# Latent attention: transposes and value products of a tile alternate on TensorE

## Chip, cores and metric

One core of a Trainium2 chip runs the whole program. The metric is device time in microseconds, first to last, of one execution; shown are the median and the ends of several. TensorE multiplies into PSUM, ScalarE and VectorE read PSUM, GpSimd works on SBUF only, SyncE issues the DMAs here.

## What is computed

Four blocks in a row on x (4 batches x 512 tokens x 512): masked attention, a quantized gated feed-forward, latent attention, and routed experts. The change touches the latent attention alone:

```python
q_hk = (hidden_q @ Wq.T).reshape(b, s, H, K)
q_big = jnp.einsum('bshk,hkq->bshq', q_hk, w_kc_q)
q_r = jnp.einsum('bshq,hqr->bhsr', q_big, W_qr)
k_r = jnp.einsum('bld,hdr->bhlr', kv_rope, W_kr)
scores = jnp.einsum('bhsr,bhlr->bhsl', q_r, k_r)
attn = jax.nn.softmax(scores, axis=-1)
ctx_c = jnp.einsum('bhsl,bld->bhsd', attn, kv_rope)
ctx_lat = jnp.einsum('bhsd,hkd->bshk', ctx_c, w_kc_kv)
out = ctx_lat.reshape(b, s, H * K) @ Wo.T
```

There are 4 batches, 16 heads and 512 queries and keys, so 4 x 16 x 4 = 256 tiles of 128 queries by 512 keys.

## The kernel before, in words

`stage_latent_attention` (from L1052) is written engine by engine, with semaphores; the order on each engine is the order of the code. Products keep float32 accuracy by splitting a number into a high part (the copy) and a low part (what the copy left, by a subtraction), and adding the products high-high, high-low and low-high; the high part is ScalarE's copy, the low part VectorE's subtraction.

A tile is a `unit(n, j)`: `iterations` (L1123) runs 32 of them (eight heads) as one pass, first pass unrolled, the middle ones in a hardware loop, the last unrolled with a tail. Each engine has its own `unit`. A pair of heads is eight units, two heads of four tiles. For tile j the engines do this:

- TensorE: two score products into `ps_s` (L1286), for tile j.
- VectorE: the row maximum, negated (L1422). ScalarE: the exponential with row sums (L1378). VectorE: the reciprocal of the sums (L1414), in its `unit` of the next tile. GpSimd: the multiply with it (L1251), into `prob`.
- TensorE, two units later (`TURN_LAG` 2): four transposes of 128x128 into `ps_p` (L1293). ScalarE copies them into the high part of `pT` (L1373), VectorE makes the low part (L1426).
- TensorE, six units later (`PV_LAG` 6): three value products into `ps_c` (L1306). One unit takes 128 of the 512 keys for all 512 queries of its head, so the first of a head's four needs all four tiles of that head turned, copied and subtracted. This is the wait on `pT_lo` at L1301, in the units with j % 4 = 2.
- ScalarE and VectorE keep a head's result as `cT` (L1385, L1432), in units with j % 4 = 2.
- TensorE, from 23 units later (`OUT_LAG`): twelve output products for each tile of four heads, four of them in each of three units out of four (L1321; none with j % 4 = 3). VectorE adds them to `acc` (L1439).
- For the next pair: query products (L1270, three in the unit with j % 8 = 2, nine in that with 3), kept by ScalarE (L1351) and VectorE (L1399) in the unit with 4; key products (L1261) at the end of the unit with 7, kept by L1358 and L1403 in the next; SyncE moves the keys.

In one unit ScalarE does, in this order: the copy of the tile turned (L1373, waits for `turned`), the exponential of tile j (L1378), `cT`, then keys or queries. VectorE: the reciprocal of tile j - 1, the maximum of tile j, the `pT` subtraction, `cT`, `acc`, then keys or queries. TensorE: scores, transposes, value products, output products, then query or key products. `turned` counts up with the fourth transpose, by

```python
for c in range(TPB):
    ins = pe.transpose(ps_p[:, at % 2, c * P:(c + 1) * P], prob[:, at % 4, c * P:(c + 1) * P], ident[:])
ins.then_inc(turned, 1)
```

and the transposes wait for GpSimd's multiply (`normed`, L1290) and for VectorE to have read the half of `ps_p` that they overwrite (L1291).

Of the kernel before, what the change touches and what calls it, by code (L numbers as in the profile page):

```python
# [7 lines left out]
P = 128  # L8
# [3 lines left out]
TPB = S // P  # L12
# [47 lines left out]
def after(eng, sem, value):  # L60

    if not isinstance(value, int) or value > 0:
        eng.wait_ge(sem, value)
# [689 lines left out]
H = 16  # L753
# [298 lines left out]
def stage_latent_attention(nc, sem, d, scr, x_out, ident, out_w):  # L1052
# [12 lines left out]
    UNITS, HEADS, ITERS = 32, 8, B * H // 8  # L1065
    TURN_LAG, PV_LAG, OUT_LAG = 2, 6, 23
    QUAD = 4
    with ExitStack() as ctx:
# [5 lines left out]
        kv = sb("l_kv", [P, 2, TPB, DC], F32R)  # L1074
# [3 lines left out]
        prob = sb("l_prob", [P, 4, S])  # L1078
        pT = sb("l_pT", [P, 2, 2, TPB, S], F32R)
# [6 lines left out]
        ps_p = ps("l_psp", [P, 2, S])  # L1086
        ps_qk = ps("l_psqk", [P, S])
        ps_c = ps("l_psc", [P, 2, S])
# [5 lines left out]
        kv_loaded = [sem(f"l_kv_loaded{c}") for c in range(TPB)]  # L1094
        pv_mm = sem("l_pv_mm")
# [13 lines left out]
        normed = sem("l_normed")  # L1109
        turned = sem("l_turned")  # L1110
        pT_hi = sem("l_pT_hi")
        pT_lo = sem("l_pT_lo")
        c_hi = sem("l_c_hi")
        c_lo = sem("l_c_lo")
# [8 lines left out]
        def iterations(eng, unit, tail):  # L1123
            for j in range(UNITS):
                unit(0, j)
            with eng.Fori(1, ITERS - 1) as n:
                for j in range(UNITS):
                    unit(n, j)
            for j in range(UNITS):
                unit(ITERS - 1, j)  # L1130
            for j in range(UNITS, UNITS + tail):
                unit(ITERS - 1, j)

        def lagged(n, j, lag):

            at = j - lag
            if isinstance(n, int) and n == 0 and at < 0:
                return None
            if at >= UNITS:
                return None  # L1140
            return at

        def next_pair(n, j):

            if j >= UNITS or (isinstance(n, int) and n == ITERS - 1 and j >= UNITS - 8):
                return None
            return n * 4 + j // 8 + 1, (j // 8 + 1) % 2
# [5 lines left out]
        def out_step(n, j):  # L1153
            at = j - OUT_LAG
            if isinstance(n, int) and n == 0 and at < 0:
                return None
            quad, i = at // 16, at % 16
            if isinstance(n, int) and n == ITERS - 1 and quad > 1:
                return None
            return quad, i // 4, i % 4  # L1160
# [93 lines left out]
        @block.tensor  # L1254
        def _(pe):
            def keys(p, slot):
                after(pe, q_lo, 2 * p)
                pe.wait_ge(w_loaded[slot], 32 * (p // 2 + 1))
                pe.wait_ge(kvT_loaded, 16 * (p // HP + 1))
                for m, (x, y) in enumerate(((0, 0), (0, 1), (1, 0))):  # L1260
                    ins = pe.matmul(ps_qk[:], kr_w[:, slot, x, :], kvT[:, y, :], start=(m == 0), stop=(m == 2))  # L1261
                ins.then_inc(k_mm, 1)

            def queries(p, slot, c):

                if c == 0:
                    pe.wait_ge(k_lo, p + 1)
                pe.wait_ge(xT_loaded[c], 16 * (p // HP + 1))
                for m, (x, y) in enumerate(((0, 0), (0, 1), (1, 0))):
                    ins = pe.matmul(ps_qk[:], a_w[:, slot, x, c, :], xT[:, c, y, :], start=(c == 0 and m == 0), stop=(c == KC - 1 and m == 2))  # L1270
                if c == KC - 1:
                    ins.then_inc(q_mm, 1)

            def unit(n, j):
                u = UNITS * n + j
                if j < UNITS:

                    pair, h, t = j // 8, j // 4 % 2, j % 4
                    if t == 0:
                        p = 4 * n + pair  # L1280
                        pe.wait_ge(q_lo, 2 * p + h + 1)
                        if h == 0:
                            pe.wait_ge(k_moved[pair % 2], 64 * (p // 2 + 1))
                    after(pe, exp_done, u - 1)
                    for x in range(2):
                        ins = pe.matmul(ps_s[:, j % 2, :], q_st[:, pair % 2, h, t * P:(t + 1) * P], k_st[:, pair % 2, h, x, :],  # L1286
                                        start=(x == 0), stop=(x == 1))
                    ins.then_inc(s_mm, 1)
                if (at := lagged(n, j, TURN_LAG)) is not None:
                    pe.wait_ge(normed, u - TURN_LAG + 1)  # L1290
                    after(pe, pT_lo, u - TURN_LAG - 1)  # L1291
                    for c in range(TPB):
                        ins = pe.transpose(ps_p[:, at % 2, c * P:(c + 1) * P], prob[:, at % 4, c * P:(c + 1) * P], ident[:])  # L1293
                    ins.then_inc(turned, 1)
                if (at := lagged(n, j, PV_LAG)) is not None:

                    c = at % 4
                    g = HEADS * n + at // 4
                    slot = (at // 4) % 2
                    if c == 0:  # L1300
                        pe.wait_ge(pT_lo, 4 * g + 4)  # L1301
                        after(pe, c_lo, g - 1)
                    if at // TPB == 0:
                        pe.wait_ge(kv_loaded[c], 16 * (g // H + 1))
                    for m, (x, y) in enumerate(((0, 0), (0, 1), (1, 0))):
                        ins = pe.matmul(ps_c[:, slot, :], kv[:, x, c, :], pT[:, slot, y, c, :],  # L1306
                                        start=(c == 0 and m == 0), stop=(c == TPB - 1 and m == 2))
                    ins.then_inc(pv_mm, 1)
                if (at := out_step(n, j)) is not None:
                    quad, t, step = at  # L1310
                    q_index = UNITS // 16 * n + quad
                    products = [(k, x, y) for k in range(QUAD) for x, y in ((0, 0), (0, 1), (1, 0))]
                    if step == 1:
                        after(pe, added, TPB * q_index + t)
                        if t == 0:
                            pe.wait_ge(c_lo, QUAD * (q_index + 1))
                    for k, x, y in products[4 * (step - 1):4 * step] if step else ():
                        slot = (QUAD * quad + k) % HEADS
                        g = (QUAD * (q_index % (H // QUAD))) + k
                        w = out_w[:, g, y, :] if isinstance(g, int) else out_w[:, bass.ds(g, 1), y, :].rearrange("p o n -> p (o n)")  # L1320
                        ins = pe.matmul(ps_o[:], cT[:, slot, x, t * P:(t + 1) * P], w, start=((k, x, y) == products[0]), stop=((k, x, y) == products[-1]))  # L1321
                    if step == 3:
                        ins.then_inc(out_mm, 1)
                if (np := next_pair(n, j)) is not None:
                    p, slot = np
                    prepare(p, slot, j % 8)
                if j % 8 == 7 and j < UNITS and not (isinstance(n, int) and n == ITERS - 1 and j // 8 >= 2):

                    keys(4 * n + j // 8 + 2, j // 8 % 2)

            def prepare(p, slot, i):
                if i == 2:
                    queries(p, slot, 0)
                elif i == 3:
                    for c in range(1, KC):
                        queries(p, slot, c)

            keys(0, 0)
            for i in range(8):
                prepare(0, 0, i)  # L1340
            keys(1, 1)
            iterations(pe, unit, OUT_LAG)

        @block.scalar
# [582 lines left out]
```

## Time and profile before

| | us |
|---|---|
| median of 3 runs | 1400.27 (1398.13 to 1402.23) |
| the profiled execution | 1393.09 |
| its span, first to last instruction | 1391.3 |
| TensorE busy | 1119.1 (80%) |
| VectorE busy | 996.7 (72%) |
| ScalarE busy | 692.5 (50%) |
| GpSimd busy | 450.0 (32%) |

The profile is of one execution of its own, some 7 us under the median. The latent attention runs from about 511 us (first score products) to about 1217 us of the span. PE is TensorE's products, PEld its weight loads, which run beside products; a product's recorded length overlaps that of the next, so what one costs is read from start to start.

### The profile page before, as it was taken

The page shows a single profiled execution, that of the slowest core. Times are in us where ns is not written, and L with a number is a line of the kernel's source. Part 1 is how long each engine was busy: PE and PEld are TensorE (multiplying, and loading weights), DVE is VectorE, ACT ScalarE, POOL GpSimd, SP SyncE. Part 2 cuts the span into 40 slices and gives each one's busy share as a digit, 9 for nine tenths or more (in the row PEclk, how much of TensorE's full clock was granted, in tenths as well). Part 3 has the DMA queues.
Part 4 walks back from the last instruction along what each step waited for, and adds up shares of the span by engine and source line. Part 5 has one row for each costly group of instructions (what it writes and reads, how often), then busy time and mean ns, then how long its engine had stood idle before and what let it go on. Part 6 is the DMA issues. An engine that isn't in the chain of part 4 may idle for free. (4 is left out here: it accounts for less than half of the span.)

```text
span 1391.3 us, 18962 instructions
## 1 busy us (share of the span) xinstructions
PE 1119.1 (80%) x5573; PEld 838.3 (60%) x5573; DVE 996.7 (72%) x1899; ACT 692.5 (50%) x1374; POOL 450.0 (32%) x403
## 2 busy tenths in 40 slices
PE   3422227988667648999999999999999999949998
PEld 1101113444255536788888888888888888737886
DVE  5999965999764427777777777777777777628885
ACT  2247694666423326655565655656555565402221
POOL 3817003454360004333333333334333333300000
PEclk8555557999867759999999999999999999978999
DMA  7401003000069882334334343342433422042101
GB/s 261 131 27 50 0 1 148 0 31 31 31 208 358 268 268 72 96 80 144 92 103 126 77 144 81 106 136 64 141 96 99 137 60 57 1 163 75 38 30 46
DMA packets 70907, 141.79 MB, mean 102 GB/s; under 512 B 8237, under 2 KB 36679, under 8 KB 69575
## 3 DMA queue, kind: packets, MB, share of 16 engines
q1 hardware_dynamic: 67943, 131.20, 30.9%
q0 software_dynamic: 2912, 9.96, 2.2%
q8 instruction: 25, 0.41, 0.1%
q14 instruction: 27, 0.22, 0.1%
HBM read 77.16 MB, written 30.42 MB: 77 GB/s over the span
## 5 line engine op out<-in xcount | busy, mean ns | idle before, releaser
L1251 POOL TENSOR_TENSOR l_prob<-l_prob,l_rinv 128x512 f32<-128x512 f32 x256 | 266.3, 1040 | 497.7 <-DVE l_rinv L1414 497.7
L1373 ACT ACTIVATE l_pT<-l_psp 128x512 fp32r<-128x512 f32 x256 | 153.0, 597 | 239.7 <-PE l_psp L1293 239.6
L1306 PE MATMUL l_psc<-l_pT,l_kv 128*128 128x512 f32 x768 | 240.9, 422 | 0.0
L1422 DVE TENSOR_REDUCE l_nmax<-l_pss 128x1 f32<-128x512 f32 x256 | 174.9, 683 | 63.1 <-PE l_pss L1286 60.4
L1426 DVE TENSOR_TENSOR l_pT<-l_psp,l_pT 128x512 fp32r<-128x512 f32 x256 | 176.7, 690 | 57.5 <-ACT l_pT L1373 56.7
L1321 PE MATMUL l_pso<-out_w,l_cT 128*128 (+1 forms) x768 | 208.9, 396 | 3.1 <-DVE l_acc L1439 3.1
L1378 ACT ACTIVATE l_prob<-l_pss,l_nmax 128x512 f32<-128x512 f32 x256 | 175.4, 685 | 46.1 <-DVE l_nmax L1422 41.0
L1321 PEld LDWEIGHTS l_pso<-out_w,l_cT 128*128 128x128 f32 x768 | 144.0, 188 | 38.7 <-DVE l_acc L1439 4.9
L1293 PE MATMUL l_psp<-ident,l_prob 128*128 128x128 f32 x1024 | 156.2, 275 | 10.4 <-POOL l_prob L1251 10.2
L1286 PE MATMUL l_pss<-l_kst,l_qst 128*128 128x512 f32 x512 | 161.4, 397 | 2.3 <-ACT l_prob L1378 1.2
L1293 PEld LDWEIGHTS l_psp<-ident,l_prob 128*128 128x128 f32 x1024 | 124.3, 140 | 55.8 <-POOL l_prob L1251 27.7
L1306 PEld LDWEIGHTS l_psc<-l_pT,l_kv 128*128 128x128 f32 x768 | 125.7, 190 | 11.2 <-DVE l_pT L1426 0.2
L1286 PEld LDWEIGHTS l_pss<-l_kst,l_qst 128*128 128x128 f32 x512 | 96.8, 190 | 26.5 <-ACT l_prob L1378 2.2
L1270 PE MATMUL l_psqk<-l_xT,l_aw 128*128 128x512 f32 x384 | 101.0, 400 | 1.4 <-DVE l_kpair L1403 1.4
L490 PE MATMUL w_pst<-ident_b,w_q 128*128 128x128 bf16 x196 | 28.3, 308 | 71.8 <-DVE w_q L521 71.8
L1270 PEld LDWEIGHTS l_psqk<-l_xT,l_aw 128*128 128x128 f32 x384 | 73.6, 193 | 18.6 <-DVE l_kpair L1403 2.1
L625 POOL TENSOR_TENSOR g_gate<-g_gate,g_up 128x1408 f32<-128x1408 f32 x16 | 50.9, 3179 | 74.2 <-DVE g_hq L712 61.2
L490 PEld LDWEIGHTS w_pst<-ident_b,w_q 128*128 128x128 bf16 x196 | 17.5, 134 | 82.6 <-DVE w_q L521 82.6
L1432 DVE TENSOR_TENSOR l_cT<-l_psc,l_cT 128x512 fp32r<-128x512 f32 x64 | 44.3, 691 | 31.8 <-ACT l_cT L1385 31.8
L667 PE MATMUL g_psg<-w_guT,tokens_qT 128*128 128x512 bf16 (+1 forms) x192 | 44.5, 385 | 19.3 <-DVE g_gate L717 12.9
L1399 DVE TENSOR_TENSOR l_qst<-l_psqk,l_qst 64x512 fp32r<-64x512 f32 x64 | 44.0, 688 | 20.4 <-ACT l_qst L1351 19.4
L204 PE MATMUL a_pss<-a_kT,a_qT 128*128 128x512 f32 (+1 forms) x32 | 26.5, 947 | 38.0 <-DVE a_z L284 21.9
(197 smaller groups left out, 1827.9 us busy)
## 6 DMA issues: line engine op xcount, KB each, us to landing
l_kst<-l_kpair SPq DMA_DIRECT2D x128, 256.0 KB, 4.4
l_aw<-s_a SPq DMA_DIRECT2D x32, 512.0 KB, 3.2
p_w<-in_head_weights SPq DMA_DIRECT2D x8, 1728.0 KB, 11.2
s_xT<-p_xT SPq DMA_DIRECT2D x16, 512.0 KB, 9.6
l_xT<-s_xT SPq DMA_DIRECT2D x16, 512.0 KB, 7.4
x_res<-in_x SPq DMA_DIRECT2D x4, 1024.0 KB, 12.3
s_x<-x_res SPq DMA_DIRECT2D x4, 1024.0 KB, 4.3
s_a<-p_a SPq DMA_DIRECT2D x8, 512.0 KB, 9.5
```

The source lines that it names most:

```text
L490: ins = pe.transpose(ps_t[:, bank, (k % 8) * P:(k % 8 + 1) * P], q[:, start + k * P:start + (k + 1) * P], ident_b[:])
L625: pool.tensor_tensor(gate[:, m % 3, :], gate[:, m % 3, :], up[:, m % 2, :], ALU.mult).then_inc(prod_done, 1)
L1251: pool.tensor_tensor(prob[:, j % 4, :], prob[:, j % 4, :], rinv[:, j % 4:j % 4 + 1].broadcast_to([P, S]), ALU.mult).then_inc(normed, 1)
L1270: ins = pe.matmul(ps_qk[:], a_w[:, slot, x, c, :], xT[:, c, y, :], start=(c == 0 and m == 0), stop=(c == KC - 1 and m == 2))
L1286: ins = pe.matmul(ps_s[:, j % 2, :], q_st[:, pair % 2, h, t * P:(t + 1) * P], k_st[:, pair % 2, h, x, :], start=(x == 0), stop=(x == 1))
L1293: ins = pe.transpose(ps_p[:, at % 2, c * P:(c + 1) * P], prob[:, at % 4, c * P:(c + 1) * P], ident[:])
L1306: ins = pe.matmul(ps_c[:, slot, :], kv[:, x, c, :], pT[:, slot, y, c, :], start=(c == 0 and m == 0), stop=(c == TPB - 1 and m == 2))
L1321: ins = pe.matmul(ps_o[:], cT[:, slot, x, t * P:(t + 1) * P], w, start=((k, x, y) == products[0]), stop=((k, x, y) == products[-1]))
L1373: act.activation(pT[:, (at // 4) % 2, 0, :, (at % 4) * P:(at % 4 + 1) * P], ps_p[:, at % 2, :].rearrange("p (c n) -> p c n", n=P), ACT.Cop ...
L1378: act.activation(prob[:, j % 4, :], ps_s[:, j % 2, :], ACT.Exp, bias=nmax[:, j % 4:j % 4 + 1], accum_out=rsum[:, j % 4:j % 4 + 1]).then_in ...
L1422: dve.tensor_reduce(nmax[:, j % 4:j % 4 + 1], ps_s[:, j % 2, :], AX_X, ALU.max, negate=True).then_inc(max_done, 1)
L1426: dve.tensor_tensor(pT[:, slot, 1, :, cols], ps_p[:, at % 2, :].rearrange("p (c n) -> p c n", n=P), pT[:, slot, 0, :, cols].bitcast(F32), ...
```

## The change

The transposes and value products move into two inner functions, `turn(n, j, at, c)` for one transpose and `sum_values(n, at, m)` for one value product, each with its waits before its first (c = 0, m = 0) and its count on its last. Where the unit begins a new head (`first`, at % 4 = 0, that is j % 4 = 2), the order is T V T V T V T; elsewhere V T V T V T T. The instructions, their operands and the semaphores are the same.

```diff
--- before.py
+++ after.py
@@ -1271,6 +1271,32 @@
                 if c == KC - 1:
                     ins.then_inc(q_mm, 1)
 
+            def turn(n, j, at, c):
+
+                if c == 0:
+                    pe.wait_ge(normed, UNITS * n + j - TURN_LAG + 1)
+                    after(pe, pT_lo, UNITS * n + j - TURN_LAG - 1)
+                ins = pe.transpose(ps_p[:, at % 2, c * P:(c + 1) * P], prob[:, at % 4, c * P:(c + 1) * P], ident[:])
+                if c == TPB - 1:
+                    ins.then_inc(turned, 1)
+
+            def sum_values(n, at, m):
+
+                c = at % 4
+                g = HEADS * n + at // 4
+                slot = (at // 4) % 2
+                if m == 0:
+                    if c == 0:
+                        pe.wait_ge(pT_lo, 4 * g + 4)
+                        after(pe, c_lo, g - 1)
+                    if at // TPB == 0:
+                        pe.wait_ge(kv_loaded[c], 16 * (g // H + 1))
+                x, y = ((0, 0), (0, 1), (1, 0))[m]
+                ins = pe.matmul(ps_c[:, slot, :], kv[:, x, c, :], pT[:, slot, y, c, :],
+                                start=(c == 0 and m == 0), stop=(c == TPB - 1 and m == 2))
+                if m == 2:
+                    ins.then_inc(pv_mm, 1)
+
             def unit(n, j):
                 u = UNITS * n + j
                 if j < UNITS:
@@ -1286,26 +1312,15 @@
                         ins = pe.matmul(ps_s[:, j % 2, :], q_st[:, pair % 2, h, t * P:(t + 1) * P], k_st[:, pair % 2, h, x, :],
                                         start=(x == 0), stop=(x == 1))
                     ins.then_inc(s_mm, 1)
-                if (at := lagged(n, j, TURN_LAG)) is not None:
-                    pe.wait_ge(normed, u - TURN_LAG + 1)
-                    after(pe, pT_lo, u - TURN_LAG - 1)
-                    for c in range(TPB):
-                        ins = pe.transpose(ps_p[:, at % 2, c * P:(c + 1) * P], prob[:, at % 4, c * P:(c + 1) * P], ident[:])
-                    ins.then_inc(turned, 1)
-                if (at := lagged(n, j, PV_LAG)) is not None:
-
-                    c = at % 4
-                    g = HEADS * n + at // 4
-                    slot = (at // 4) % 2
-                    if c == 0:
-                        pe.wait_ge(pT_lo, 4 * g + 4)
-                        after(pe, c_lo, g - 1)
-                    if at // TPB == 0:
-                        pe.wait_ge(kv_loaded[c], 16 * (g // H + 1))
-                    for m, (x, y) in enumerate(((0, 0), (0, 1), (1, 0))):
-                        ins = pe.matmul(ps_c[:, slot, :], kv[:, x, c, :], pT[:, slot, y, c, :],
-                                        start=(c == 0 and m == 0), stop=(c == TPB - 1 and m == 2))
-                    ins.then_inc(pv_mm, 1)
+                turning, summing = lagged(n, j, TURN_LAG), lagged(n, j, PV_LAG)
+                first = summing is not None and summing % 4 == 0
+                for i in range(TPB):
+                    if first and turning is not None:
+                        turn(n, j, turning, i)
+                    if summing is not None and i < 3:
+                        sum_values(n, summing, i)
+                    if not first and turning is not None:
+                        turn(n, j, turning, i)
                 if (at := out_step(n, j)) is not None:
                     quad, t, step = at
                     q_index = UNITS // 16 * n + quad
```

## Rows read from the trace of the kernel before

**Rows 1.** The page: busy time by engine, and the group of the transposes (L1293).

```profile
PE 1119.1 (80%) x5573; PEld 838.3 (60%) x5573; DVE 996.7 (72%) x1899; ACT 692.5 (50%) x1374; POOL 450.0 (32%) x403
...
L1293 PE MATMUL l_psp<-ident,l_prob 128*128 128x128 f32 x1024 | 156.2, 275 | 10.4 <-POOL l_prob L1251 10.2
```

**Rows 2.** Busy time by stretches: stretch, length, busy time (instructions) by engine, PEclk, DMA.

```profile
540.00:560.00 20.00, 16.99 (x88) 13.07 (x88) 14.53 (x30) 12.95 (x30) 8.31 (x9) 1.00 0.32 85
...
700.00:800.00 100.00, 100.00 (x508) 81.60 (x507) 73.14 (x143) 59.43 (x134) 37.98 (x38) 1.00 0.36 99
```

**Rows 3.** Order of time on TensorE, 822 to 837 us: start, length, line, operation, tiles.

```profile
822.84 2.21 PE L1270 MATMUL l_psqk<-l_xT,l_aw 128*128 128x512 f32 x9
...
824.89 0.62 PE L1286 MATMUL l_pss<-l_kst,l_qst 128*128 128x512 f32 x2
...
825.35 0.60 PE L1293 MATMUL l_psp<-ident,l_prob 128*128 128x128 f32 x4
...
826.49 1.09 PE L1321 MATMUL l_pso<-out_w,l_cT 128*128 x4
...
827.42 0.62 PE L1286 MATMUL l_pss<-l_kst,l_qst 128*128 128x512 f32 x2
...
829.94 0.63 PE L1286 MATMUL l_pss<-l_kst,l_qst 128*128 128x512 f32 x2
...
832.65 0.63 PE L1286 MATMUL l_pss<-l_kst,l_qst 128*128 128x512 f32 x2
...
834.94 0.62 PE L1286 MATMUL l_pss<-l_kst,l_qst 128*128 128x512 f32 x2
```

**Rows 4.** Order of time on TensorE's weight loads (PEld) and products, short stretches, 825 to 831.

```profile
825.68 0.19 PEld L1306 LDWEIGHTS l_psc<-l_pT,l_kv 128*128 128x128 f32 x1
...
825.79 0.19 PEld L1306 LDWEIGHTS l_psc<-l_pT,l_kv 128*128 128x128 f32 x1
...
826.02 0.19 PEld L1306 LDWEIGHTS l_psc<-l_pT,l_kv 128*128 128x128 f32 x1
...
826.02 0.40 PE L1306 MATMUL l_psc<-l_pT,l_kv 128*128 128x512 f32 x1
...
830.53 0.14 PEld L1293 LDWEIGHTS l_psp<-ident,l_prob 128*128 128x128 f32 x1 [0.40 <-POOL l_prob L1251]
...
830.59 0.14 PEld L1293 LDWEIGHTS l_psp<-ident,l_prob 128*128 128x128 f32 x1
```

**Rows 5.** Order of time on ScalarE, VectorE and GpSimd, steps 4 to 6, 825 to 831.

```profile
825.99 0.60 ACT L1373 ACTIVATE l_pT<-l_psp 128x512 fp32r<-128x512 f32 x1 [2.38 <-PE l_psp L1293]
...
826.48 0.68 ACT L1378 ACTIVATE l_prob<-l_pss,l_nmax 128x512 f32<-128x512 f32 x1
...
826.62 0.69 DVE L1426 TENSOR_TENSOR l_pT<-l_psp,l_pT 128x512 fp32r<-128x512 f32 x1 [0.38 <-ACT l_pT L1373]
...
827.14 1.20 ACT L1351 ACTIVATE l_qst<-l_psqk 64x512 fp32r<-64x512 f32 x2
...
827.75 1.41 DVE L1399 TENSOR_TENSOR l_qst<-l_psqk,l_qst 64x512 fp32r<-64x512 f32 x2 [0.45 <-ACT l_qst L1351]
...
829.19 0.16 DVE L1414 RECIPROCAL l_rinv<-l_rsum 128x1 f32<-128x1 f32 x1
...
829.44 1.04 POOL L1251 TENSOR_TENSOR l_prob<-l_prob,l_rinv 128x512 f32<-128x512 f32 x1 [3.98 <-DVE l_rinv L1414]
...
830.00 0.68 DVE L1426 TENSOR_TENSOR l_pT<-l_psp,l_pT 128x512 fp32r<-128x512 f32 x1
```

**Rows 6.** The same view, from the copy in step 6 to GpSimd's multiply in step 7.

```profile
831.30 0.60 ACT L1373 ACTIVATE l_pT<-l_psp 128x512 fp32r<-128x512 f32 x1 [0.41 <-PE l_psp L1293]
...
833.93 1.04 POOL L1251 TENSOR_TENSOR l_prob<-l_prob,l_rinv 128x512 f32<-128x512 f32 x1 [1.72 <-DVE l_rinv L1414]
```

**Rows 7.** Order of time on TensorE at the stage's opening: a step 6 without output products.

```profile
544.84 0.62 PE L1286 MATMUL l_pss<-l_kst,l_qst 128*128 128x512 f32 x2
...
547.28 0.66 PE L1293 MATMUL l_psp<-ident,l_prob 128*128 128x128 f32 x4 [1.82 <-POOL l_prob L1251]
```


## Prediction

> **What bounds the kernel now.** I read the page first, then busy time by stretches, then the order of time on TensorE alone, then on all engines. By the page TensorE is the busiest engine, 80% of the span, and the idle time put down to its transposes is 10.4 us in all, 10.2 of it released by GpSimd's multiply [rows 1]. A share over the whole span mixes stages, so I cut it: between 700 and 800 us, inside the latent attention, TensorE is busy 100.00 of 100 us at a granted clock of 1.00, while near the stage's opening, 540 to 560, it is busy 16.99 of 20 [rows 2]. So the steady part is paced by TensorE, and the question is what one tile's work takes there, and who comes close to making it wait.
>
> The work comes in groups of eight tile steps (one pair of heads). I call them step 0 to 7; in rows 3 step 4 starts at 824.89, right behind the nine query products, step 6 at 829.94, step 7 at 832.65, the next step 0 at 834.94. A step is S (two score products), the block of T (four transposes) and V (three value products), and O (four output products, except in steps 3 and 7, which hold query or key products instead). Step 4 gives the pieces [rows 3]: S 0.46 us (824.89 to 825.35), T and V together 1.14 (825.35 to 826.49), O 0.93 (826.49 to 827.42), 2.53 in all. Step 6 takes 2.71, because its T starts at 830.53 and not at 829.94 + 0.46 = 830.40 [rows 3, 4]: a real wait once in eight steps, although the windows show no idle time.
>
> That wait has a chain behind it [rows 5]: in step 4 ScalarE copies the turned tile (825.99), then takes the exponential (826.48), then keeps the queries (827.14); VectorE subtracts them (827.75) and only then reaches its reciprocal (829.19); GpSimd scales the tile (829.44, 1.04 us), and TensorE's transpose starts 0.05 after its end. The chain hangs on the copy, which waits for the last transpose of step 4.
>
> **What the change costs on TensorE itself.** Nothing is added or removed: four T and three V stay, and no DMA, SP or GpSimd instruction moves. What one T takes: from the first T (825.35) to the load of the first V (825.68), which starts with the fourth T, are three T, 0.11 each; to the load of the second V (825.79) it is 0.11 again, so a T followed by a V costs what a T followed by a T costs [rows 3, 4]. The three V take 826.49 - 825.79 = 0.70, 0.23 each. V followed by T isn't in the trace; the nearest row is S followed by T, 0.46 for two products, again 0.23 each [rows 3]. The sum of a block is the same in any order.
>
> Could a T get cheaper with its weight load under a long V? Where TensorE had waited, the first T's load starts at 830.53 and the second's at 830.59: an exposed load takes 0.06, yet T follows T at 0.11, so the transpose itself fills the slot, and a hidden load saves nothing. Also, the third V's load starts at 826.02, together with the second V and not before it: a load runs one product ahead, not two [rows 4]. I take zero. The bounds: a gain of 0.05 for each of the three T behind a V, if a slot fell to the 0.06 of the exposed load; a loss of some 0.01 a step, the rounding of these rows, for the four changes of kind that a block has more.
>
> The Trainium skill ("TensorE: Matmul & The Clock Gate", section "LDWEIGHTS (loading the stationary operand)") reads the slot the other way: a load takes the 128 columns divided by 1.2 per ns, 107 ns, and the section "Back-to-back issue gap" gives 56 ns for an isolated product of 128 columns. By that the 0.11 is the load, and hidden it would fall to about 0.06, the lower bound above (estimate from that page: the sum would then come to about 1410 us, the second rival). The trace disagrees on the load, with its 0.06.
>
> **What it moves: the last transpose.** The copy waits for the fourth T. Before, that T starts 0.33 into the block (three T); after, with V T V T V T T, three V stand ahead of it too: 0.33 + 0.70 = 1.03. In the form that starts with T (steps 2 and 6) the fourth T also has all three V ahead. So the copy, and all behind it on ScalarE, comes **0.70 us later in every step**; ScalarE is in order, so the exponential, which needs no transpose of its own step, is queued behind it, then VectorE's reciprocal behind that. Three places have no room for 0.70:
>
> - *Step 6, transpose and first value product.* The reciprocal stands at 829.19 - 824.89 = 4.30 after the start of step 4, and becomes 5.00. VectorE's pT subtraction comes 0.81 behind it (830.00) and lasts 0.68 [rows 5]; that one was no limit before, as V came behind all four T. Now the first V stands behind one T only, and it waits for this subtraction: 5.00 + 0.81 + 0.68 + 0.05 = 6.54 for its load, 0.06 to 0.11 more for the product (the two slots above). Undisturbed, that V would start at 2 x 2.53 + 0.46 + 0.11 = 5.63. Loss 0.97 to 1.02. The T alone would lose 0.70 + the present wait. Step 6 already pays 0.18 (2.71 against 2.53), so **0.79 to 0.84 new**.
> - *Step 2, first value product.* It waits for the pT subtraction of the tile turned in step 1. From that fourth T: copy at 0.31 (825.99 - 825.68), subtraction 0.63 behind the copy (826.62), 0.69 long, 0.05 to TensorE: 1.68 [rows 4, 5]. TensorE's way there: 0.11 + O 0.93 + S 0.46 = 1.50 to the load, behind which one T of 0.11 runs. **0.13 to 0.18 new**; before there were 0.70 (V) and three T more.
> - *Step 0, transpose.* The tile scored in step 6: from that copy to GpSimd's multiply 2.63 us (831.30 to 833.93; c's copy and subtraction lie between) [rows 6]. From the fourth T: 0.31 to 0.39 (831.30 against 830.91, 830.53 plus 0.06 and three slots of 0.11), 2.63, 1.04, 0.05 and a load of 0.06: 4.09 to 4.17. TensorE: 0.11 + 0.93 + step 7's 2.29 (832.65 to 834.94) + 0.46 + one V 0.23 = 4.02 [rows 3]. **0.07 to 0.15 new**.
>
> Elsewhere there is room: step 3 is the longest, with nine query products (2.21 us of them at 822.84 [rows 3]), and covers c's and acc's work; O in step 0 waits for VectorE's addition into acc, queued behind step 7's pT subtraction: copy 1.10 + 0.70 after S, 0.63, 0.69 and as much again for the addition (estimate from the same shape), 3.81, against 2.29 + 0.46 + 1.14 - 0.11 = 3.78 where O's load is due. I cost it at nothing; without that cover it would be some 0.05 a group.
>
> **The sum.** Per eight steps 0.79 to 0.84 + 0.13 to 0.18 + 0.07 to 0.15 = 0.99 to 1.17, taken as 1.08. The stage has 256 tiles, 32 groups; the first three have no output products yet and the last no next pair, so 28 groups: 28 to 33 us, taken as 30. In the opening TensorE waits already: at 544.84 + 0.46 = 545.30 a T is due and starts at 547.28 [rows 7]. There the 0.70 and the V's 0.1 go wholly into the time, at four such places (steps 2 and 6 of two groups): 3 us. Last group and drain: 0.7 for one last late tile, and some 0.5 for shorter steps: 1 us. Together 34 us.
>
> The profiled execution took 1393.09 us, its span 1391.3; with 34 it would be 1427. The median of the runs shown is 1400.27, 7 above it; I add the 34 to that: **1434 us**, 2.4% slower.
>
> **Rivals.**
> 1. *The lateness reaches one place only.* If the first V's waits in steps 2 and 6 and the T in step 0 are covered by latencies shorter than I read, 0.70 a group remains: 28 x 0.70 + 3 + 1 = 24, 1424 us. For it: the terms beside the 0.70 are differences of 0.1. Against: step 6's V waits on VectorE's order, which the rows show.
> 2. *Slots of 0.06.* Each T behind a V saves 0.05, 1.2 us a group. But then TensorE reaches its waits sooner: losses by the same working grow to about 1.4 a group, as the chain's 0.55 lateness meets steps shorter by 0.15. Net +0.2 x 28 + 4 = 10, 1410 us.
> 3. *Faster: the transposes vanish under the products.* Place: the three T that stand behind a V. Price: up to 0.11 each, 2.6 us a group. The chain then loses 1.9 (fourth T 0.37 late, two steps shorter by 0.33 each): net -0.7 x 28 + 3 = -17, 1383 us. It decides from about 0.07 saved of each 0.11. For it: only that V followed by T isn't seen. Against: T before V costs a full 0.11 at the present boundary [rows 4].
> 4. *The alternation itself costs*: 0.03 at each of the four more changes of kind, where the rows show under 0.01, would be 0.12 a step, over some 240 steps 29 us, 1463 us.
>
> **Chances.** The forecast 0.72; rival 1 0.09; rival 2 0.05; rival 3 0.09; rival 4 0.05. About 0.3% can be told from no change here (4 us, near the spread of the runs shown). Faster by more: rival 3 and a little of 2, 0.10. Within: where the saving sits near rival 3's turning point, 0.05. Slower: 0.85. The range takes in the forecast's terms (32 to 38 with their ends), rival 1, a little under it, and a part of rival 4: 1412 to 1448.
>
> **What would show it.** In the profile after: a group of eight steps takes about 1.1 us more, step 6 about 3.5 instead of 2.71 and the others what they took, but for 0.1 in steps 0 and 2; ScalarE's copy starts 1.8 after S, not 1.1; GpSimd's and VectorE's release of l_psp and l_psc stand as idle time before TensorE's loads; the block takes 1.14 where nothing waits. Wrong: a block under 1.10 (T cheaper), step 6 still near 2.7, or the copy not moved by 0.7.

## The result, and the profile after

| | before | after |
|---|---|---|
| median, us (6 runs each) | 1397.59 (1393.61 to 1402.23) | 1441.02 (1439.47 to 1443.79) |
| ratio | | 1.0314 (95%: 1.0289 to 1.0340) |
| profiled execution, us | 1393.09 | 1442.73 |
| its span, us | 1391.3 | 1440.9 |

The change makes the kernel 3.1% slower, 43 us by the medians; forecast were 34 us, 2.4%.

First the page of the changed kernel: busy time by engine, then the transposes (their line is now 1279), products and weight loads apart, and the loads of the value products (1295).

```profile
PE 1148.2 (80%) x5573; PEld 832.0 (58%) x5573; DVE 991.5 (69%) x1899; ACT 692.3 (48%) x1374; POOL 450.3 (31%) x403
...
L1279 PE MATMUL l_psp<-ident,l_prob 128*128 128x128 f32 x1024 | 251.7, 278 | 32.6 <-POOL l_prob L1251 32.6
...
L1279 PEld LDWEIGHTS l_psp<-ident,l_prob 128*128 128x128 f32 x1024 | 144.6, 142 | 85.8 <-POOL l_prob L1251 61.6
...
L1295 PEld LDWEIGHTS l_psc<-l_pT,l_kv 128*128 128x128 f32 x768 | 147.2, 192 | 53.4 <-DVE l_pT L1441 2.7
```

Against [rows 1]: the same number of instructions, TensorE still at 80%, but the idle time in front of the transposes, put down to GpSimd's multiply, is 32.6 us for the products and 61.6 for the loads, where the products had 10.2 and the loads, by the page of the kernel before, 27.7:

```profile
L1293 PEld LDWEIGHTS l_psp<-ident,l_prob 128*128 128x128 f32 x1024 | 124.3, 140 | 55.8 <-POOL l_prob L1251 27.7
```

Of the 53.4 us before the loads of the value products only 2.7 are put down to VectorE; the V's wait for pT is read below from the order of time instead. Busy time by stretches, the one of [rows 2]:

```profile
700.00:800.00 100.00, 97.43 (x479) 75.09 (x478) 67.66 (x133) 55.71 (x125) 36.44 (x35) 1.00 0.36 100
```

TensorE is no longer without a gap, at a granted clock of 1.00 as before. Then the order of time on TensorE, steps 4 to 6 of one group, which answers to [rows 3, 4]:

```profile
897.54 0.62 PE L1312 MATMUL l_pss<-l_kst,l_qst 128*128 128x512 f32 x2
897.99 0.39 PE L1295 MATMUL l_psc<-l_pT,l_kv 128*128 128x512 f32 x1
898.23 0.27 PE L1279 MATMUL l_psp<-ident,l_prob 128*128 128x128 f32 x1
898.25 0.48 PE L1295 MATMUL l_psc<-l_pT,l_kv 128*128 128x512 f32 x1
898.57 0.27 PE L1279 MATMUL l_psp<-ident,l_prob 128*128 128x128 f32 x1
898.60 0.48 PE L1295 MATMUL l_psc<-l_pT,l_kv 128*128 128x512 f32 x1
898.91 0.38 PE L1279 MATMUL l_psp<-ident,l_prob 128*128 128x128 f32 x2
899.05 1.18 PE L1336 MATMUL l_pso<-out_w,l_cT 128*128 x4
900.07 0.63 PE L1312 MATMUL l_pss<-l_kst,l_qst 128*128 128x512 f32 x2
...
902.61 0.63 PE L1312 MATMUL l_pss<-l_kst,l_qst 128*128 128x512 f32 x2
903.88 0.33 PE L1279 MATMUL l_psp<-ident,l_prob 128*128 128x128 f32 x1 [0.64 <-POOL l_prob L1251]
904.23 0.49 PE L1295 MATMUL l_psc<-l_pT,l_kv 128*128 128x512 f32 x1
904.55 0.27 PE L1279 MATMUL l_psp<-ident,l_prob 128*128 128x128 f32 x1
...
906.29 0.39 PE L1312 MATMUL l_pss<-l_kst,l_qst 128*128 128x512 f32 x1
```

Read it in two halves. In step 4 nothing waits: from S to S it takes 2.53 (897.54 to 900.07), as before, but the last two T stand at 898.91 and 0.11 later, behind all three V. From one V to the next is 0.35 (898.25 to 898.60), which is 0.23 + 0.11: a T behind a V is not cheaper than a T behind a T. In step 6 the first T is due at 902.61 + 0.46 = 903.07 and starts at 903.88. Last the chain behind it, which answers to [rows 5]; the end has the loads (PEld) of the first T and the first V:

```profile
899.33 0.60 ACT L1388 ACTIVATE l_pT<-l_psp 128x512 fp32r<-128x512 f32 x1 [2.40 <-PE l_psp L1279]
899.83 0.68 ACT L1393 ACTIVATE l_prob<-l_pss,l_nmax 128x512 f32<-128x512 f32 x1
...
900.49 1.20 ACT L1366 ACTIVATE l_qst<-l_psqk 64x512 fp32r<-64x512 f32 x2
...
901.10 1.41 DVE L1414 TENSOR_TENSOR l_qst<-l_psqk,l_qst 64x512 fp32r<-64x512 f32 x2 [0.45 <-ACT l_qst L1366]
...
902.54 0.17 DVE L1429 RECIPROCAL l_rinv<-l_rsum 128x1 f32<-128x1 f32 x1
...
902.79 1.04 POOL L1251 TENSOR_TENSOR l_prob<-l_prob,l_rinv 128x512 f32<-128x512 f32 x1 [4.01 <-DVE l_rinv L1429]
903.35 0.68 DVE L1441 TENSOR_TENSOR l_pT<-l_psp,l_pT 128x512 fp32r<-128x512 f32 x1
...
903.88 0.14 PEld L1279 LDWEIGHTS l_psp<-ident,l_prob 128*128 128x128 f32 x1 [1.08 <-POOL l_prob L1251]
...
904.22 0.19 PEld L1295 LDWEIGHTS l_psc<-l_pT,l_kv 128*128 128x128 f32 x1 [0.20 <-issue]
```

ScalarE's copy starts 1.79 after S (899.33 - 897.54), where it was 1.10; the reciprocal stands at 902.54 - 897.54 = 5.00 after the start of step 4, where it was 4.30. Everything behind the copy moved by 0.70.

To compare kernels I take the mean length of each step, from the start of its first score product to that of the next step's, over the 27 groups of tiles 32 to 247 in the profiled execution. "Late" is how much later than before the fourth transpose stands in most blocks. The kernel before was run again beside the experiments, and each ratio is to its runs there (medians 1397.59 to 1400.08).

| kernel | late | step 0 | step 2 | step 6 | eight steps | median us | ratio to before (95%) |
|---|---|---|---|---|---|---|---|
| before | 0 | 2.53 | 3.23 | 2.70 | 21.94 | | 1 |
| changed | 0.70 | 2.71 | 3.43 | 3.57 | 23.28 | 1441.02 | 1.0314 (1.0289 to 1.0340) |
| groups swapped | 0.70 | 2.66 | 3.25 | 3.41 | 22.81 | 1426.49 | 1.0204 (1.0154 to 1.0254) |
| one V ahead | 0.23 | 2.53 | 3.23 | 2.95 | 22.24 | 1410.45 | 1.0087 (1.0060 to 1.0115) |
| two V ahead | 0.47 | 2.68 | 3.23 | 3.24 | 22.66 | 1420.89 | 1.0175 (1.0118 to 1.0232) |
| steps 2, 6 grouped | 0.70 | 2.66 | 3.24 | 3.39 | 22.85 | 1427.82 | 1.0222 (1.0165 to 1.0279) |
| changed, queries split | 0.70 | 2.71 | 3.43 | 2.82 | 22.53 | 1418.32 | 1.0157 (1.0125 to 1.0188) |
| before, queries split | 0 | 2.53 | 3.23 | 2.53 | 21.76 | 1388.90 | 0.9937 (0.9915 to 0.9960) |
| changed, acc first | 0.70 | 2.67 | 3.43 | 3.57 | 23.24 | 1439.97 | 1.0303 (1.0255 to 1.0351) |

### The profile page after: what moved, and what is told of

The parts are those of the page before. It is cut to its first block and busy times, and to the rows that moved or that the text cites. A ratio compares the mean times of both kernels' runs of the same rounds, so it can differ in the third digit from the quotient of the medians.

```text
span 1440.9 us, 18962 instructions
## 1 busy us (share of the span) xinstructions
PE 1148.2 (80%) x5573; PEld 832.0 (58%) x5573; DVE 991.5 (69%) x1899; ACT 692.3 (48%) x1374; POOL 450.3 (31%) x403
## 5 line engine op out<-in xcount | busy, mean ns | idle before, releaser
L1295 PE MATMUL l_psc<-l_pT,l_kv 128*128 128x512 f32 x768 | 289.1, 462 | 0.6 <-DVE l_pT L1441 0.5
L1279 PE MATMUL l_psp<-ident,l_prob 128*128 128x128 f32 x1024 | 251.7, 278 | 32.6 <-POOL l_prob L1251 32.6
L1336 PE MATMUL l_pso<-out_w,l_cT 128*128 (+1 forms) x768 | 224.7, 416 | 3.1 <-DVE l_acc L1454 3.1
L1279 PEld LDWEIGHTS l_psp<-ident,l_prob 128*128 128x128 f32 x1024 | 144.6, 142 | 85.8 <-POOL l_prob L1251 61.6
L1295 PEld LDWEIGHTS l_psc<-l_pT,l_kv 128*128 128x128 f32 x768 | 147.2, 192 | 53.4 <-DVE l_pT L1441 2.7
L1312 PE MATMUL l_pss<-l_kst,l_qst 128*128 128x512 f32 x512 | 164.3, 403 | 2.2 <-ACT l_prob L1393 1.2
L1336 PEld LDWEIGHTS l_pso<-out_w,l_cT 128*128 128x128 f32 x768 | 130.8, 189 | 28.6 <-DVE l_acc L1454 4.9
L1270 PE MATMUL l_psqk<-l_xT,l_aw 128*128 128x512 f32 x384 | 104.7, 409 | 1.4 <-DVE l_kpair L1418 1.4
```

## The experiments

The loop of the changed kernel that lays out T and V was replaced by a written order, in which `turn` and `sum_values` keep their waits before their first. ORDER stands here for a tuple of pairs such as ("T", 0), written out in each kernel; below it is given by its letters alone, and lines left out of a diff are marked by dots.

```diff
-                for i in range(TPB):
-                    if first and turning is not None:
+                for kind, i in ORDER:
+                    if kind == "T" and turning is not None:
                         turn(n, j, turning, i)
-                    if summing is not None and i < 3:
+                    if kind == "V" and summing is not None:
                         sum_values(n, summing, i)
...
```

**Groups swapped.** Lateness without alternation.

```diff
+ORDER = TTTTVVV if first else VVVTTTT
```

> The two groups stay whole but change places: V V V T T T T in six of eight steps, T T T T V V V in steps 2 and 6. No alternation at all, but the fourth transpose is as late (0.70) in six steps as in the changed kernel. Theory A (the lateness of the fourth transpose is what costs): step 6 loses about 0.70 to GpSimd's multiply as it did, but its first V stands behind four T and does not wait for pT, and steps 0 and 2 lose under 0.1: eight steps take 22.7 to 22.8 us (before 21.96, after 23.28), the ratio to before is 1.016 to 1.021. Theory B (going to and fro between T and V costs): no such changes, so the time of before, 1.000, eight steps 21.9 to 22.0.

Measured: ratio 1.0204, eight steps 22.81, step 6 at 3.41. Theory A. With not one alternation most of the loss is there, and step 6 is 0.71 above the kernel before. One thing didn't fit: step 0 at 2.66, though the transpose it was forecast to wait for is not late here (see "Acc first").

**One V ahead, two V ahead.** The dose.

```diff
+ORDER = TTTVTVV
```

> Order T T T V T V V in every step: one V ahead of the fourth T, which comes 0.23 later than before. Theory A: step 6 takes 2.70 + 0.23 = 2.93, nothing else moves, eight steps 22.2 us, ratio 1.005 to 1.007. Theory B: three changes between T and V where before has one and the changed kernel five or six, so some 40% of its loss: ratio about 1.012, spread evenly over the eight steps.

```diff
+ORDER = TTVTVTV
```

> Order T T V T V T V in every step: two V ahead of the fourth T, 0.47 later than before. Theory A: step 6 takes 2.70 + 0.47 = 3.17, its first V stands behind two T and just escapes the pT wait, step 0 loses about 0.1: eight steps 22.5 to 22.6 us, ratio 1.011 to 1.015. Theory B: five changes between T and V, as many as the changed kernel: ratio 1.025 to 1.031.

Measured: step 6 at 2.95 and 3.24, that is 0.25 and 0.54 above before for 0.23 and 0.47 of lateness; 0.70 gave 0.69 and 0.71 where the first V doesn't wait. Step 6 follows the lateness at about one for one, and with one V ahead it holds 0.25 of the 0.30 us that the group loses; theory B wanted that loss spread over the steps. With two V ahead there are as many changes of kind as in the changed kernel, and 1.0175 instead of 1.0314. The totals came out a little above what A gave (1.0087 against 1.007 at most, 1.0175 against 1.015): with two V ahead by step 0 (2.68), and in both by the opening (63.5 and 66.0 us for the first 24 tiles, where the kernel before took 59.6). With two V ahead, the first V of step 6 did not escape the wait for pT, though the expectation had it so: its load stands 0.05 behind the subtraction's end in 20 of 27 groups.

**Steps 2 and 6 grouped.** The alternation stays in six of eight steps.

```diff
+ORDER = TTTTVVV if first else VTVTVTT
```

> As the changed kernel (V T V T V T T) in six of eight steps, but steps 2 and 6 have T T T T V V V as before. Theory A: step 6 keeps the 0.70 of GpSimd's multiply and sheds the first V's wait for pT; step 2 has no wait; step 0 has none either, as the fourth T of step 6 is no longer late: eight steps 22.7 to 22.8 us, the same as with the groups swapped, ratio 1.016 to 1.021. Theory B: six of eight steps alternate, so three quarters of the loss: ratio about 1.023, and clearly above the run with the groups swapped.

Measured: 1.0222 and 22.85, beside 1.0204 and 22.81 of the swapped groups. The ratio alone does not decide: it lies above A's 1.021 and near B's 1.023. But B also wanted it clearly above the swapped groups, and that it is not. What both have above A's 22.8 is step 0. Alternating in six steps of eight costs 0.04 us a group against not alternating at all, about 1 us in the stage. Step 2 is back at 3.24: its 0.20 was the first V's wait for pT. In step 6, by the order of time on TensorE,

```profile
916.62 0.63 PE L1312 MATMUL l_pss<-l_kst,l_qst 128*128 128x512 f32 x2
917.89 0.66 PE L1279 MATMUL l_psp<-ident,l_prob 128*128 128x128 f32 x4 [0.64 <-POOL l_prob L1251]
918.31 0.94 PE L1295 MATMUL l_psc<-l_pT,l_kv 128*128 128x512 f32 x3
```

the T still starts 1.27 after S, but V follows at 918.31, 0.42 behind the first T, which is an exposed load and the slots of the four T (0.06 and some 0.36) and no wait: the rest of the changed kernel's step 6 (3.57 against 3.39) was that V's wait too.

**Queries split.** The same 0.7 taken out of the chain at another place: the second half of a pair's queries is kept one step later.

```diff
 def unit(n, j):                                  # ScalarE
...
+    if j % 8 == 5 and (np := next_pair(n, j)) is not None:
+        keep_queries(np[0], np[1], 1)
     if j < UNITS:
...
     def prepare(p, slot, i):                     # VectorE
-        if i == 4:
-            keep_queries(p, slot)
+        if i in (4, 5):
+            keep_queries(p, slot, i - 4)
```

> The changed kernel's order on TensorE, untouched; on ScalarE the second half of a pair's queries is copied in step 5, between the pT copy and the exponential, and on VectorE subtracted at the end of step 5, not in step 4. This takes about 0.7 out of the chain from step 4's copy to step 5's reciprocal, as much as the change put in. Theory A: step 6 falls from 3.57 to about 2.80 (the T waits no longer than before, the first V still about 0.1 to 0.15 more for pT), steps 0 and 2 keep their 2.71 and 2.73, eight steps 22.5 us; ratio to before 1.013 to 1.018 instead of 1.031. Theory B (going to and fro costs): TensorE's order is the same, so nothing is won, 1.031. If the wait only moves on to step 7 (the reciprocal of step 5's tile is later by the same 0.7), eight steps stay near 23.2.

> The kernel before with the same split of the queries, nothing else. Theory A: the only steady wait of the kernel before, 0.18 in step 6, is gone, eight steps take 21.78 us instead of 21.96; 28 groups give 5 us, the opening about 1: ratio 0.994 to 0.998. If the wait moves to step 7 instead, eight steps stay at 21.96 and the ratio is 1.000.

Measured: on the changed kernel step 6 falls from 3.57 to 2.82, steps 0 and 2 stay at 2.71 and 3.43 (the 2.73 of the expectation was a slip for step 2, which holds three query products), eight steps 22.53, ratio 1.0157. TensorE's order is the very same, so the 0.75 us a group that went was waiting on the chain and not a cost of the alternation. Of it 0.18 goes from the kernel before as well (below); the other 0.57 are of the change's own 1.34. What is left of the loss with the queries split in both kernels, 0.77 a group (22.53 against 21.76), lies in steps 0 and 2, which stay at 0.18 and 0.20 above before, and in 0.29 of step 6. On the kernel before the only steady wait goes, as TensorE's order of time in step 6 shows:

```profile
921.01 0.62 PE L1286 MATMUL l_pss<-l_kst,l_qst 128*128 128x512 f32 x2
921.47 0.60 PE L1293 MATMUL l_psp<-ident,l_prob 128*128 128x128 f32 x4
...
923.54 0.62 PE L1286 MATMUL l_pss<-l_kst,l_qst 128*128 128x512 f32 x2
```

The T starts 0.46 behind S; step 6 takes 2.53 like its neighbours, the wait did not move to step 7, and the kernel is at 1388.90 us, ratio 0.9937 (0.9915 to 0.9960). **This version is the fastest of all, 0.6% under the kernel before.** The 0.18 a group gives 5 us of the 9 by which the medians differ; where the other 4 come from is not shown, as the profiled execution of this version was its slowest and has an opening no shorter than that of before (60.1 us against 59.6).

**Acc first.** Step 0's unexplained part. In the run with steps 2 and 6 grouped, step 0 of one group has this on VectorE and on the loads:

```profile
900.09 0.68 DVE L1452 TENSOR_TENSOR l_acc<-l_pso,l_acc 128x512 f32<-128x512 f32 x1
...
901.05 0.53 PEld L1334 LDWEIGHTS l_pso<-out_w,l_cT 128*128 128x128 f32 x3 [0.19 <-issue]
```

The addition into acc ends at 900.77, and O's first load comes at 901.05, with 0.19 of idle put down to "issue": no engine is named as what it waited for. So the output products may wait for acc, and what stands behind that wait (working out which weights to take, in registers, in groups whose head is counted at run time) may come on top. The addition was moved ahead of the pT subtraction:

```diff
+                if j % 4 == 3 and (at := out_step(n, j - 1)) is not None:
+                    ...
+                    dve.tensor_tensor(acc[:, t, :], ps_o[:], acc[:, t, :], ALU.add).then_inc(added, 1)
                 if (at := lagged(n, j, TURN_LAG)) is not None:
...
```

> The changed kernel, but on VectorE the addition into acc stands ahead of the pT subtraction (steps 3 and 7), so it ends some 0.65 earlier. If step 0's extra time in the runs so far (2.71 instead of 2.54) is in good part the output products waiting for acc, then working out their addresses behind that wait, about 0.1 of it goes: step 0 at 2.58 to 2.62, what remains being the transpose that waits for GpSimd; eight steps 23.1 to 23.2 instead of 23.28, some 3 us in all, ratio 1.027 to 1.031. If step 0 only waits for GpSimd's multiply, nothing moves: 2.71.

Measured: step 0 went from 2.71 to 2.67, not to 2.62; the ratio, 1.0303, can't be told from the changed kernel's. By group it is clearer: in the changed kernel the typical step 0 of a pass's four groups takes 2.74, 2.75, 2.67 and 2.75, with acc first 2.74, 2.66, 2.67 and 2.67. So O's start behind acc was the limit in two groups of four, worth 0.08 there, and O's load then follows the last T at once:

```profile
905.74 0.38 PE L1279 MATMUL l_psp<-ident,l_prob 128*128 128x128 f32 x2
...
905.85 0.76 PEld L1336 LDWEIGHTS l_pso<-out_w,l_cT 128*128 128x128 f32 x4
```

In the others the transpose that waits for GpSimd is the limit, as forecast, at 0.14 (0.21 in a pass's first group) where 0.07 to 0.15 was reckoned. The expectation put too much on acc: the two waits overlap, and taking one away uncovers the other.

Whether the addition is late or the register work behind it takes the time can be read from the run with steps 2 and 6 grouped. There the addition ends 1.42 behind S in every group. In the first, second and fourth group of a pass of the hardware loop, O's load comes 0.20 to 0.32 behind that end, a register instruction for it lies between (L1334, at 900.90 in the group above), and step 0 takes 2.65 to 2.77. In the third group, and in the last pass, which is unrolled, no register instruction stands at L1334; there the load comes 0.06 to 0.07 behind that end, and step 0 takes 2.53 or 2.54. One step 0 of the last pass:

```profile
1152.01 0.68 DVE L1452 TENSOR_TENSOR l_acc<-l_pso,l_acc 128x512 f32<-128x512 f32 x1
...
1152.76 0.77 PEld L1334 LDWEIGHTS l_pso<-out_w,l_cT 128*128 128x128 f32 x4
```

So it is the register work behind the wait that costs, not the addition's lateness. The groups swapped show the same, 2.53 against 2.65 to 2.77, which is their unexpected step 0.

## Why the prediction came out as it did

**The block of T and V takes the same time in any order.** Held: step 4 takes 2.53 in both kernels, and V to V is 0.35. The Trainium skill ("TensorE: Matmul & The Clock Gate", section "LDWEIGHTS (loading the stationary operand)") puts the load of 128 columns at 107 ns; by that the slot of a T behind a V would fall to about 0.06, as the prediction's estimate from that page has it, and V to V to 0.29. The trace disagrees, with 0.35. Rivals 2 and 3 needed cheaper transposes, and a V to V of 0.35 with a T between leaves them out. Rival 4, a cost of the alternation itself, is there at 0.01 to 0.02 in steps that don't wait (steps 1, 4 and 5; step 1 goes from 2.53 to 2.55 and stays at 2.53 with the groups swapped), not at 0.12. The 0.03 of step 3 (3.64 to 3.67) is no such cost: with the groups swapped it is at 3.66.

**The copy and all behind it comes 0.70 later.** Held to the hundredth: copy at 1.79, reciprocal at 5.00. That it is the lateness that costs is shown from two sides: by the dose (one and two V ahead), and by taking the same time out of the chain elsewhere (queries split).

**Step 6**: 0.79 to 0.84 new was forecast, 0.87 measured as a mean (3.57 - 2.70). The first V waits on top of the T, as forecast, and in 19 of the 27 groups its load comes 0.05 or 0.06 behind the subtraction's end, as forecast; such a step takes some 3.54, that is 0.84 new. The step shown above is of the other kind, the first group of a pass of the loop: the subtraction ends at 903.35 + 0.68 = 904.03, the load was due at 904.08 and came at 904.22, with 0.20 of idle put down to "issue", and the step takes 3.68. Those six groups make the mean.

**Step 2**: 0.13 to 0.18 forecast, 0.20 measured. **Step 0**: 0.07 to 0.15 forecast, 0.19 measured; here a step of the prediction failed: O's wait for acc was costed at nothing, with 0.05 should the cover go, and it took 0.08 in two groups of four. Not that the addition was later than reckoned: it ended 1.42 behind S, where the prediction's sum gives 3.81 - 2.29 = 1.52. The prediction had no term for the register work behind that wait, 0.20 and more. **The other five steps** were costed at nothing and took 0.08 together.

So a steady group lost 1.34 and not 1.08, and the 28 groups 36.9 us instead of 30. **The opening** was under-sized: 67.7 us for the first 24 tiles against 59.6, 8 and not 3. The four named places lost 0.78, 0.84, 0.78 and 0.95, 3.4 in all, as forecast; the rest lies mainly in two other steps (4.12 against 2.43, 3.84 against 2.42) that fell into stretches of lower clock (last section). With acc first, which has the same order on TensorE, the opening took 63.7, so a part of the 8 may belong to this one execution. The tail took 1.5. With a stage that began 3.1 later for reasons ahead of the change, that is the 49.6 us between the two profiled executions; the medians are 43.4 apart, since the profiled one of before was 4.5 under its median and that of the changed kernel 1.7 above its own.

The time itself, 1441 against a forecast of 1434, looks closer than the loss, 43 against 34, by luck: the forecast started from a median of 1400.27, and with three more runs that median is 1397.59.

Rival 1, a lateness that reaches one place only, is out by steps 0 and 2, and by the V's wait in step 6.

## What to carry to other kernels

On an engine whose work is the same in any order, the order still sets when each result is released: count, for each moved instruction that releases another engine, how much later it comes, and follow that engine's queue to the next wait. Alternating short and long products to hide loads is worth trying only where the short one's slot is set by its load; measure an exposed load first. Where one step in eight has a wait, look for work to move off the chain of that step: here that gained 0.6%, and reordering the engine that waits lost 3.1%.

## What the runs showed of the hardware that was not expected

A wait on TensorE can cost more than the lateness of what it waits for, where register work stands behind it. In step 6 of the changed kernel a T's load comes 0.05 behind GpSimd's end in all 27 groups. The first V's load comes 0.19 or 0.20 behind the subtraction's end in the first group of each pass of the loop, with a register instruction (L1293) between, and 0.05 in the unrolled last pass. O's load comes 0.20 to 0.32 behind the addition's end with such instructions between and 0.06 to 0.07 without (run with steps 2 and 6 grouped). No run moved the register work ahead of the wait, so whether that would win the time back is open.

In the opening, where TensorE waits for other engines, the granted clock falls in some executions. Busy time by stretches, the columns of [rows 2], of the changed kernel,

```profile
520.00:530.00 10.00, 8.20 (x36) 6.30 (x34) 5.88 (x13) 5.46 (x12) 3.12 (x3) 0.83 0.59 159
530.00:540.00 10.00, 8.86 (x33) 6.84 (x34) 5.09 (x11) 4.10 (x10) 4.16 (x4) 0.66 0.01 2
```

and of the kernel before with the queries split:

```profile
520.00:530.00 10.00, 8.53 (x36) 6.46 (x34) 5.50 (x12) 4.47 (x11) 4.15 (x4) 0.72 0.73 198
530.00:540.00 10.00, 8.06 (x36) 6.40 (x37) 7.49 (x15) 6.32 (x17) 4.16 (x4) 0.83 0.11 40
```

The figure behind the five engines, PEclk, is a mean over the stretch of the two levels, 1.2 and 2.4 GHz: 0.83 and 0.66 in the slower kernel, 0.72 and 0.83 in the fastest. The second of the two long steps of the changed kernel lies from 578.3 to 582.1, at 0.57:

```profile
578.00:582.00 4.00, 4.00 (x15) 3.00 (x14) 2.08 (x5) 2.14 (x5) 1.29 (x2) 0.57 0.00 0
```

The kernel before had 1.00 in its profile from 520 us to the end of the stage, and with acc first it was 1.00 from 530 to 540 and 0.83 from 550 to 560. So the slow stretches of the opening differ between profiled executions and go with some microseconds of it; with one profile a kernel, how much of that the change brought stays open.
